# AdaLN attention block on eight cores: first two key pairs in plain fp32, contracted tile by tile as the modulated input appears

## The edit

Key pairs 0 and 1 are now both plain fp32 (pair 1 was split before). Their weights arrive in two parts, contraction tiles 0 and 1 between modulation chunks 1 and 2, tiles 2 and 3 behind chunk 3. TensorE runs their matmuls tile by tile, each as soon as its tile of `h` is there: two tiles between the sums of chunks 1 and 2, two after those of chunk 3. The queries of pairs 0 and 1 follow behind them. VectorE weighs shift and scale of chunks 1 to 3 together (256 columns, before 128), and TensorE sums the weighed chunk over partitions with two matmuls, so that its shift matmuls of chunks 1 to 3 fall away. VectorE weighs half of chunk 3 before it reads chunk 2's sums and half after. The warming matmuls rise from 20 to 26, and banks, slots and counts follow.

```diff
-WARM, WARM_TAIL = 20, 5
+WARM, WARM_TAIL = 26, 5
-STREAM_ORDER = [(j, p) for p in range(PAIRS - 1) for j in "qk"] + [("k", PAIRS - 1), ("q", PAIRS - 1)]
+EARLY = [("k", 0), ("k", 1)]
+STREAM_ORDER = (EARLY + [("q", 0), ("q", 1)] + [(j, p) for p in range(2, PAIRS - 1) for j in "qk"]
+                + [("k", PAIRS - 1), ("q", PAIRS - 1)])
...
+            def load_early(part):
+
+                tiles = slice(2 * part, 2 * part + 2)
+                for i, (_, p) in enumerate(EARLY):
+                    sp.dma_start(raw_pair[:, i, :, tiles], wk[p][:, :, tiles]).then_inc(early_in[part], 16)
...
             load_mod1(0)
             load_mod1(1)
+            load_early(0)
             load_mod1(2)
             load_mod1(3)
-            load_stream(0)
-            load_stream(1)
-            load_stream(2)
-            load_stream(3)
-            for i in range(4, STREAM):
+            load_early(1)
+            for i in range(len(EARLY), STREAM):
...
+            square_k(0)
             square_q(0)
-            hi_head(2)
-            square_k(0)
-            hi_head(3)
-            for p in range(1, PAIRS):
-                if p > 1:
+            square_k(1)
+            hi_w(2)
+            square_q(1)
+            for p in range(2, PAIRS):
+                if p > 2:
...
-            for i in range(KT):
-                if i + 1 < KT:
-                    for k in range(KT):
-                        weigh_scale(i + 1, k)
-                modulation1(i)
+            for k in range(KT):
+                weigh_chunk(1, k)
+            modulation1(0)
+            modulation1(1)
+            for k in range(KT):
+                weigh_chunk(2, k)
+            weigh_chunk(3, 0)
+            weigh_chunk(3, 1)
+            modulation1(2)
+            weigh_chunk(3, 2)
+            weigh_chunk(3, 3)
+            modulation1(3)
...
+            bias_k(0)
+            bias_k(1)
             gain_q(0)
-            bias_k(0)
-            lo_head(2)
-            lo_head(3)
+            lo_w(2)
+            gain_q(1)
...
+            def sum_chunk(i):
+                pe.wait_ge(mod1_weighed, KT * i)
                 after(pe, mod1_ready, 2 * (i - 2) + 2)
+                for m in range(2):
+                    last = mm(mod_bank[i % 2][:, m * P:(m + 1) * P], chunk_acc[i % 2][:, m * P:(m + 1) * P], ones[:], start=True, stop=True)
                 last.then_inc(mod1_mm, 1)
+
+            def early_keys(k):
+                pe.wait_ge(early_in[k // 2], 32)
+                pe.wait_ge(h_ready, k + 1)
+                for n in range(2 * len(EARLY)):
+                    last = mm(k_place(n), raw_pair[:, n // 2, n % 2, k, :], h[:, k, :], start=k == 0, stop=k == KT - 1)
+                    if n % 2 and k == KT - 1:
+                        last.then_inc(k_mm, 1)
...
-            mod1_columns(1)
-            mod1_columns(2)
-            mod1_columns(3)
-            pe.wait_ge(raw_in[0], LANDED["q", 0])
-            for k in range(KT):
-                pe.wait_ge(h_ready, k + 1)
-                for n in range(2):
-                    last = queries(n, k)
-            last.then_inc(q_mm, 1)
-            for n in range(2):
-                pe.wait_ge(head_in[0][n], 16)
-                for k in range(KT):
-                    last = mm(k_place(n), first_k[:, n, k, :], h[:, k, :], start=k == 0, stop=k == KT - 1)
-            last.then_inc(k_mm, 1)
+            sum_chunk(1)
+            early_keys(0)
+            early_keys(1)
+            sum_chunk(2)
+            sum_chunk(3)
+            early_keys(2)
+            early_keys(3)
...
+            query_pair(0)
             query_pair(1)
             pe.wait_ge(h_lo, KT)
-            key_pair(1)
             for p in range(2, PAIRS - 1):
                 query_pair(p)
                 key_pair(p)
```

More of the change, by code:

```diff
@@ L57 @@
 GATED_WO = H - 3
-STREAM_ORDER = [(j, p) for p in range(PAIRS - 1) for j in "qk"] + [("k", PAIRS - 1), ("q", PAIRS - 1)]
+EARLY = [("k", 0), ("k", 1)]
+STREAM_ORDER = (EARLY + [("q", 0), ("q", 1)] + [(j, p) for p in range(2, PAIRS - 1) for j in "qk"]
+                + [("k", PAIRS - 1), ("q", PAIRS - 1)])
 SLOT = {item: i % RAW for i, item in enumerate(STREAM_ORDER)}
-BY_HEAD = (("k", 0), ("k", 1))
-LANDED = {item: 16 * sum(SLOT[o] == i % RAW and o not in BY_HEAD for o in STREAM_ORDER[:i + 1])
+LANDED = {item: 16 * sum(SLOT[o] == i % RAW and o not in EARLY for o in STREAM_ORDER[:i + 1])
           for i, item in enumerate(STREAM_ORDER)}
@@ L117, in adaln_block @@
         raw_pair = w_raw[:, :].rearrange(pair, s=RAW, j=2, k=KT)
-        first_k = raw_pair[:, SLOT["k", 0]]
         hi_pair = w_hi[:, :].rearrange(pair, s=SPLIT, j=2, k=KT)
@@ L132, in adaln_block @@
         mod_acc = early[:, :].rearrange("p (m d) -> p m d", m=4)
-        scale_acc = [work[:, i * P:(i + 1) * P] for i in range(2)]
+        chunk_acc = [work[:, i * 2 * P:(i + 1) * 2 * P] for i in range(2)]
         squared_k = [work[:, i * 2 * S:(i + 1) * 2 * S] for i in range(2)]
@@ L161, in adaln_block @@
         raw_in = [sem(f"raw_in{i}") for i in range(RAW)]
-        head_in = [[sem(f"head_in{p}{j}") for j in range(2)] for p in range(2)]
+        early_in = [sem(f"early_in{i}") for i in range(2)]
         wv_in = [sem(f"wv_in{i}") for i in range(WV_SLOTS)]
@@ L197, in k_place @@
             j = n % 2
-            return k_bank[j if n < 2 else (n // 2 + 1) % BANKS][:, j * S:(j + 1) * S]
+            return (bank[(0, 1, 4, 5)[n]] if n < 4 else k_bank[n // 2 % BANKS])[:, j * S:(j + 1) * S]
         def q_place(n):
             j = n % 2
-            return q_bank[j if n < 2 else (n // 2 + 1) % BANKS][:, j * OWN:(j + 1) * OWN]
+            return q_bank[(n // 2 + 2) % BANKS][:, j * OWN:(j + 1) * OWN]
         def o_place(n):
@@ L218, in load_stream @@
                     held, m = STREAM_ORDER[i - RAW]
-                    if held == "k" and m:
-                        sp.wait_ge(w_lo_done, 2 * m)
+                    if held == "k" and m >= len(EARLY):
+                        sp.wait_ge(w_lo_done, 2 * m - 2)
                     elif held == "k":
-                        sp.wait_ge(k_mm, 1)
+                        sp.wait_ge(k_mm, m + 1)
                     else:
@@ L225, in load_stream @@
                 src = (wq if j == "q" else wk)[p]
-                if (j, p) in BY_HEAD:
-                    for n in range(2):
-                        sp.dma_start(raw_pair[:, i % RAW, n], src[:, n]).then_inc(head_in[p][n], 16)
-                else:
-                    sp.dma_start(raw_pair[:, i % RAW], src).then_inc(raw_in[i % RAW], 16)
+                sp.dma_start(raw_pair[:, i % RAW], src).then_inc(raw_in[i % RAW], 16)
+            def load_early(part):
+                tiles = slice(2 * part, 2 * part + 2)
+                for i, (_, p) in enumerate(EARLY):
+                    sp.dma_start(raw_pair[:, i, :, tiles], wk[p][:, :, tiles]).then_inc(early_in[part], 16)
             def load_wv(c):
@@ L265, in _ @@
             sp.wait_ge(q_mm, PAIRS)
-            sp.wait_ge(w_lo_done, H - 2)
+            sp.wait_ge(w_lo_done, H - 4)
             load_mod2(0)
@@ L311, in hi_w @@
                 nc.scalar.activation(hi_pair[:, p % SPLIT], raw_pair[:, SLOT["k", p]], ACT.Copy).then_inc(w_hi_done, 2)
-            def hi_head(n):
-                act.wait_ge(head_in[1][n % 2], 16)
-                nc.scalar.activation(hi_pair[:, 1, n % 2], raw_pair[:, SLOT["k", 1], n % 2], ACT.Copy).then_inc(w_hi_done, 1)
             def affine(k):
@@ L490, in lo_w, with weigh_chunk @@
             def lo_w(p):
-                dve.wait_ge(w_hi_done, 2 * p)
+                dve.wait_ge(w_hi_done, 2 * p - 2)
                 nc.vector.tensor_tensor(lo_pair[:, p % SPLIT], raw_pair[:, SLOT["k", p]], hi_pair[:, p % SPLIT].bitcast(F32),
                                         ALU.subtract).then_inc(w_lo_done, 2)
[L495 to L502, removed]
+            def weigh_chunk(i, k):
+                acc = chunk_acc[i % 2]
                 if k == 0:
@@ L505, in weigh_scale @@
                     after(dve, mod1_mm, i - 1 if i > 2 else 0)
-                    ins = nc.vector.tensor_scalar(acc, tile, silu[:, 2, 0:1], None, ALU.mult)
+                    ins = nc.vector.tensor_scalar(acc, mod_w1[:, i, 0], silu[:, 2, 0:1], None, ALU.mult)
                 else:
                     dve.wait_ge(mod1_weighed, KT * (i - 1) + k)
-                    ins = nc.vector.scalar_tensor_tensor(out=acc, in0=tile, scalar=silu[:, 2, k:k + 1], in1=acc, op0=ALU.mult, op1=ALU.add)
+                    ins = nc.vector.scalar_tensor_tensor(out=acc, in0=mod_w1[:, i, k], scalar=silu[:, 2, k:k + 1], in1=acc,
+                                                         op0=ALU.mult, op1=ALU.add)
                 ins.then_inc(mod1_weighed, 1)
-            for i in range(KT):
-                if i + 1 < KT:
-                    for k in range(KT):
-                        weigh_scale(i + 1, k)
-                modulation1(i)
+            for k in range(KT):
```

(54 more changed lines are left out.)

## What the kernel has to compute

```python
mod = (silu(c) @ Wmod).reshape(4, 6, 1, 512)
sa, ca, ga, sb, cb, gb = six rows of mod
ga, gb = sign(ga) * max(|ga|, 0.25), sign(gb) * max(|gb|, 0.25)
h = layernorm(x) * (1 + ca) + sa
q, k, v = h @ Wq + bq, h @ Wk + bk, h @ Wv + bv
q, k = rms_norm(q) * gq, rms_norm(k) * gk        # over all 4096
x = x + ga * (softmax(q k^T / sqrt(128)) v @ Wo + bo)
h = layernorm(x) * (1 + cb) + sb
x = x + gb * (h @ W^T + bias + LoRA(h))
```

## Baseline

| what | value |
|---|---|
| median of 3 runs | 224.48 us (223.9 to 224.55) |
| the profiled execution's own time | 224.01 us |
| span of its slowest core, core 2 | 222.2 us |
| busy share: TensorE matmul, weight load, VectorE, ScalarE | 97%, 82%, 68%, 50% |
| share of the chain of waits: TensorE, DMA, VectorE, ScalarE | 78%, 10%, 5%, 2% |
| granted TensorE clock, all cores | 1.0 |
| HBM read | 42.55 MB, 193 GB/s |

### One profiled run, no edit

The page is one execution under the profiler, slowest core; times in us unless marked ns, Lnnn a source line. Parts: engine busy times, 40 slices in busy tenths (PEclk is TensorE's granted clock), DMA queues, the critical chain, the costliest instruction groups (busy, mean ns, idle before and its releaser), DMA issues.

```text
span 222.2 us, 3976 instructions; the slowest of 8 cores (220.4 to 222.2 us)
## 1 busy us (share of the span) xinstructions
PE 214.5 (97%) x1348; PEld 183.3 (82%) x1348; DVE 150.4 (68%) x396; ACT 110.8 (50%) x253; POOL 0.9 (0%) x8
## 2 busy tenths in 40 slices
PE   6989999999999999999999999999999999997985
PEld 6979999999999999997877767676777777784865
DVE  1766856777768779837766865876868876755551
ACT  5024445553644455543965744665666665535420
POOL 1000000000000000000000000000000000000000
PEclk9999999999999999999999999999999999999999
DMA  5999898998996991097136799959644832332001
GB/s 101 294 310 357 233 313 302 254 279 287 227 336 229 293 297 75 3 220 252 47 111 171 185 220 288 316 164 329 204 102 167 305 77 69 94 94 66 31 0 47
DMA packets 17011, 43.07 MB, mean 194 GB/s; under 512 B 2144, under 2 KB 2656, under 8 KB 16352
## 3 DMA queue, kind: packets, MB, share of 16 engines
q1 hardware_dynamic: 16704, 42.74, 64.3%
q10 hardware_dynamic: 288, 0.08, 0.2%
HBM read 42.55 MB, written 0.26 MB: 193 GB/s over the span
## 4 chain that ended last, share of the span: by engine, by line
PE 78%; DMA 10%; DVE 5%; ACT 2%; issue 2%; SPq 2%; DVEq 0%; ACTq 0%
PE bank L782 19%; PE bank L840 15%; PE bank L777 13%; PE bank L896 9%; PE bank L866 5%; DMA w_raw<-wmod_late 5%; PE bank L888 5%; DMA wv_raw<-wmod_early 5%; PE bank L878 3%; PE bank L990 2%; PE bank L808 2%; PE bank L929 1%; DVE work L606 1%; PE bank L903 1%; PE bank L918 1%
## 5 line engine op out<-in xcount | busy, mean ns | idle before, releaser
L840 PE MATMUL bank<-w_hi,hcat 128*128 128x512 f32 x128 | 45.2, 434 | 0.5 <-DVE v L620 0.4
L782 PE MATMUL bank<-hcat,w_hi 128*128 128x256 f32 x240 | 44.8, 287 | 0.0
L782 PEld LDWEIGHTS bank<-hcat,w_hi 128*128 128x128 f32 x240 | 37.2, 191 | 0.0
L782 PE MATMUL bank<-hcat,w_lo 128*128 128x256 f32 x120 | 33.9, 283 | 0.0
L777 PE MATMUL bank<-h,w_raw 128*128 128x128 f32 x256 | 31.2, 275 | 0.0
L896 PE MATMUL bank<-wo_raw,oT 128*128 128x512 f32 x58 | 29.8, 595 | 0.4 <-ACT oT L402 0.4
L777 PEld LDWEIGHTS bank<-h,w_raw 128*128 128x128 f32 x256 | 30.1, 192 | 0.1
L840 PEld LDWEIGHTS bank<-w_hi,hcat 128*128 128x128 f32 x128 | 23.8, 189 | 5.6 <-DVE v L620 0.9
L606 DVE CUSTOM_DVE_ANT_0 work<-bank,rk 128x256 f32<-128x256 f32 x32 | 13.5, 423 | 18.6 <-PE bank L866 17.5
L396 ACT ACTIVATE work<-bank 128x256 f32<-128x256 f32 x32 | 12.3, 383 | 26.1 <-PE bank L878 26.1
L840 PE MATMUL bank<-w_lo,hcat 128*128 128x512 f32 x64 | 25.2, 394 | 0.0
(11 more groups left out here) (136 smaller groups left out, 277.1 us busy)
## 6 DMA issues: line engine op xcount, KB each, us to landing
w_raw<-wq SPq DMA_DIRECT2D x16, 512.0 KB, 6.2
wv_raw<-wv SPq DMA_DIRECT2D x32, 256.0 KB, 7.0
wo_raw<-wo SPq DMA_DIRECT2D x32, 256.0 KB, 3.8
w_raw<-wk SPq DMA_DIRECT2D x14, 512.0 KB, 6.7
w_raw<-wmod_late SPq DMA_DIRECT2D x4, 1024.0 KB, 7.3
wv_raw<-wmod_early SPq DMA_DIRECT2D x4, 512.0 KB, 8.7
w_raw<-wk SPq DMA_DIRECT2D x4, 256.0 KB, 12.8
w_raw<-w_ffn SPq DMA_DIRECT2D x1, 1024.0 KB, 8.2
```

What stands on the lines that cost most here:

```text
L782: last = mm(k_place(n), lhs[:, s, n % 2, k, :], hcat[:, k, rhs], start=k == 0 and i == 0, stop=k == KT - 1 and i == 2)
L840: last = mm(v_bank[t][:, :], hcat[:, k, lhs], rhs[:, s], start=k == 0 and i == 0, stop=k == KT - 1 and i == 2)
```

## Timing with the edit

The kernel now needs 0.52% more time.

The changed kernel is slower: a median of 225.36 us in 22 runs, where the kernel before took 224.20 us in 22 runs beside it. The ratio is 1.0052, with a 95% interval of 1.003 to 1.0074.

The account below looks back on a forecast made before the run. TensorE, nearly always busy from keys 2 on, was taken as the bound; last sums at 19.4 us against a break-even of 19.7 left a 0.3 us gain, possibly held back. Forecast 224.2 us, in effect no change, range 223.0 to 225.7.

Parts of the forecast that it names:

- the moment at which keys 2 begin: Start of the third key pair on TensorE, 28.43 us before; the change is worth what it does to this moment.
- the break-even: Start of the program: to lose nothing, the last modulation sums must end by 19.7 us.
- 8.7 us of work behind the last modulation sums: TensorE before keys 2: 3.45 us of keys and three times about 1.75 us of queries remain.
- the 19.4 forecast: End of the last modulation sums: 18.5 us from weighing, then reading chunk 2's sums, handoffs and two matmuls bring 19.4.
- the 0.3 us of gain: At the start of keys 2: what is left with the last sums ending at 19.4 us against 19.7.
- begin chunk 2 at 14.9 us: VectorE's start on chunk 2: the first key parts push its landing to where chunk 3 landed, 14.9 us.
- weigh chunks 2 and 3 in a row: VectorE in the start: two chunks at about 1.8 us each, one after the other, end at 18.5 us.
- The price of the weighing step: VectorE on 256 columns: estimated 0.48 us, between 0.38 at 128 and 0.75 at 512.
- the keys of pair 1 are dearer in fp32: TensorE on keys 1: plain fp32 takes 3.45 us, a split pair 2.9.
- The six more warming matmuls: TensorE at the start: about 1.5 us, delaying the transposes, but chunk 2 lands later still.
- The split of pair 2's weights: Before keys 2: now behind the keys' biases and squares, it may hold back the 0.3 us gain.
- Slow landing of the short rows: Early key parts' loads: chunks 2 and 3 come 1.5 us later, TensorE idles, time 225.8 us; slower had chance 0.27.

Follow-up runs that it names:

- all three edits: The changed kernel with 20 warming matmuls, all of chunk 3 weighed before chunk 2's sums are read, and feed-forward weights loaded at head 8 instead of 4; ratio 0.9991.

## Looking back

### Why the prediction was wrong

The changed kernel took 225.36 us for 224.20, a ratio of 1.0052 (1.003 to 1.0074). No change was forecast, 224.2 us. The main cause is the start: on the mean of the eight cores TensorE begins keys 2, the third pair of keys, from where both kernels run the same program, at 28.43 us for 27.84, 0.59 us later. A second profile with the same start, of the changed kernel with one late load moved, gave 28.54 us on its four cores at the full clock. The rest, 0.47 us on the mean core of the one profiled execution, is mostly a late wait for a load near 140 us, whose share the runs do not settle.

**What bounds the kernel.** The prediction said that the change is worth what it does to the moment at which keys 2 begin. That held for the greater part. From there to the end of the span the kernel before took 193.1 us, the kernel before with more warming matmuls 193.3, the changed kernel with 20 warming matmuls, chunk 3 weighed in one go and one late load moved 193.2, and the changed kernel as it is 193.6.

**The failed step: the break-even was read from one core.** The prediction took the start of keys 2 in the kernel before as 28.43 us, from the slowest core, and subtracted 8.7 us of work behind the last modulation sums to get 19.7 us, before which these sums had to end. The 8.7 came out at 8.75 (in the changed kernel, as the mean of its cores, from 19.68 to 28.43). But that core of the kernel before was the last of eight to reach keys 2; the others did so from 27.50 to 28.28. Their mean, 27.84, less 8.75 allows 19.1 us. The sums ended at 19.68, 0.3 us behind the 19.4 forecast. So the 0.3 us of gain stood on that core alone, where it came as 0.38, and the mean core lost 0.59: 0.6 us of the miss is the break-even and 0.3 the sums. The slowest core of one execution is slow by chance: the last to begin keys 2 was core 2 in the kernel before, core 1 in the changed kernel and core 0 in the kernel before with 26 warming matmuls.

**That 19.4 came near was in part luck.** The prediction let VectorE begin chunk 2 at 14.9 us and weigh chunks 2 and 3 in a row. It began at 14.16 as the mean of the cores, 0.7 us earlier. Then it did not weigh in a row: it stopped in the middle of chunk 3 to read chunk 2's sums, which waited behind two tiles of keys on TensorE. The two misses go against each other.

**Why the last sums end so late.** In the kernel before, TensorE did not set the pace of the start. Where the chunks had landed VectorE did: it took 1.49 us a chunk, and TensorE 1.12 where it had to catch up, so TensorE's shift matmuls lay in that shadow. On six of the eight cores VectorE waited for chunk 2 to land as well, 0.34 to 1.23 us. The rows below are VectorE on core 0 of the kernel before, reading a chunk's sums and weighing the next:

```profile
12.49 0.15 DVE L481 COPY mod<-bank 128x1 f32<-128x1 f32 x1
...
12.94 1.13 DVE L509 SCALAR_TENSOR_TENSOR work<-wv_raw,silu,work 128x128 f32<-128x128 f32 x3
13.98 0.15 DVE L481 COPY mod<-bank 128x1 f32<-128x1 f32 x1
...
14.43 1.12 DVE L509 SCALAR_TENSOR_TENSOR work<-wv_raw,silu,work 128x128 f32<-128x128 f32 x3
15.47 0.15 DVE L481 COPY mod<-bank 128x1 f32<-128x1 f32 x1
```

The change takes the shift matmuls of three chunks, about 1.06 us each, away from TensorE, which had time for them, and gives their weighing to VectorE, which had none where it set the pace (1.87 us a chunk for 1.41). It then strings the sums on TensorE behind two tiles of keys: the sums of chunk 2 are weighed at 15.65 us on core 2 and run at 16.75, behind the keys; VectorE reads them at 17.39, weighs the second half of chunk 3, and TensorE idles 1.23 us until 18.58. Each engine waits for the other in turn, on every core: VectorE 0.17 to 1.36 us for the sums of chunk 2, then TensorE 1.23 us for VectorE. From the first tile of the keys to the third this took 5.91 us on each of the eight cores. Where VectorE instead weighs chunk 3 in one go, it took 5.20 on cores on which the chunks had landed. What the move of the weighing to VectorE costs by itself was not tried.

That a busy TensorE can have time to spare is seen in the two chunks of those rows, 12.49 to 13.98 and 13.98 to 15.47 us of core 0 (the stretch and its length in us, then busy us and instructions of PE, PEld, DVE, ACT, POOL, then the granted clock, the DMA share and GB/s):

```profile
12.49:13.98 1.49, 1.49 (x14) 1.33 (x12) 1.38 (x8) 0.56 (x1) 0.00 (x0) 1.00 0.92 333
13.98:15.47 1.49, 1.38 (x11) 1.19 (x10) 1.38 (x8) 0.56 (x1) 0.00 (x0) 1.00 1.07 290
```

Matmuls fill 2.87 of 2.98 us (96%), weight loads 2.52 (85%), while 1.12 of 1.49 us a chunk (75%) are enough where TensorE catches up. The Trainium skill (Trainium Kernel Development and Optimization, Best Practices) advises to judge how far TensorE is from its roofline by its share of peak work (MFU) and the busy share of its weight loads, and not by that of its matmuls. The trace agrees in so far as the weight loads come nearer to the 75%, but they too hide part of the slack.

**The price of the weighing step** was estimated at 0.48 us on 256 columns and measured 0.483. That the keys of pair 1 are dearer in fp32 (3.45 us for 2.9, read from the kernel before) was not tried alone.

**The six more warming matmuls** were put at 1.5 us and said to cost nothing, since chunk 2 lands later. They made the row of warming matmuls 0.67 us longer on core 2 (8.12 us for 7.45). In the kernel before they cost nothing that the time shows: alone they moved the first sums by 0.90 us and the last by 0.12, and the time by a ratio of 0.9995 (0.9975 to 1.0015). The reason there is VectorE's pace, and on part of the cores the landing of chunk 2. In the changed kernel the reason given does not hold: on all eight cores VectorE had weighed chunk 2 0.3 to 1.5 us before TensorE took it up. What holds TensorE up there is the chain to the early keys; on cores 2, 5 and 6 it has no wait of its own from the warming to the sums of chunk 1, on the other five it waits for a chunk or for VectorE. So by these rows the longer warming can delay three cores at most, by about 0.7 us; what it costs stays open, as with 20 of them chunk 0 landed late on four cores.

**The split of pair 2's weights**, behind the biases and squares of the early keys, was named as what may hold the gain back, and it did. On all eight cores keys 2 begin 0.05 us after VectorE ends this split. Here are the split, the last two matmuls of the queries and the first of keys 2 on core 2 of the changed kernel:

```profile
26.77 1.23 DVE L489 TENSOR_TENSOR w_lo<-w_raw,w_hi 128x1024 fp32r<-128x1024 f32 x1 [0.80 <-ACT w_hi L311]
27.72 0.39 PE L789 MATMUL bank<-h,w_raw 128*128 128x128 f32 x2
28.05 0.51 PE L794 MATMUL bank<-hcat,w_hi 128*128 128x256 f32 x2
```

And the last five of the queries and the first of keys 2 on core 2 of the kernel before:

```profile
27.95 0.72 PE L777 MATMUL bank<-h,w_raw 128*128 128x128 f32 x5
28.43 0.36 PE L782 MATMUL bank<-hcat,w_hi 128*128 128x256 f32 x1
```

The matmuls of the queries begin 0.11 us apart, so the last one begins at 27.83 in the changed kernel and at 28.40 in the kernel before. Keys 2 follow 0.21 us behind it on every core of the changed kernel, and 0.03 on seven of the eight of the kernel before. So about 0.2 of the 0.59 us is this wait; no row lists it as one, since the last query matmul is shown as running until 28.11. It is there in the same size with all three edits, where keys 2 begin at 28.03 us, 0.2 behind the kernel before.

**Slow landing of the short rows**, named as the way to a slower time (225.8 us), is not what happened, though the time came near: the keys' first tile waited for the modulated input, not for its weights, on all eight cores, and chunk 2 was weighed before TensorE took it up.

**What was not foreseen: the late wait.** On three of eight cores of the changed kernel TensorE waited 0.92 to 1.47 us near 141 us, behind VectorE's wait of 3.25 to 3.80 us for a 1 MB load; where VectorE waited 2.8 us or less, here and in the other profiles, TensorE waited 0.43 us at most there. With the 1 MB load just ahead of it moved four heads later, VectorE's wait fell to 0.8 us or less on all cores, and the mean span of cores at the full clock was 221.50 us in one run and 221.85 in another, against 222.02 for the changed kernel and 221.32 for the kernel before. So 0.2 to 0.5 us hangs on it, and by the second run it may be nothing. Whether the change brings this wait, through the phase of the cores against one another, or one execution happened to have it, stays open: the changed kernel was profiled once with all cores at the full clock.

**The two together.** With 20 warming matmuls, chunk 3 weighed in one go and the load moved, the changed kernel began keys 2 at 28.03 us, had a mean span of 221.21 us (220.99 to 221.46), and took 224.87 us as the median of three, a ratio of 0.9991 (0.9943 to 1.0039). The interval is wide, but the mean span is no longer above that of the kernel before beside it (221.32), and 0.8 us under that of the changed kernel in its own runs. How the loss divides is known less well: about 0.6 for the start from profiles, and 0.2 to 0.5 for the late wait from spans.

### What to carry to other kernels

Read a break-even from all cores, not from the slowest one: a row of the slowest core carries its bad luck, and a change is then credited with what is only chance. Before you take work from an engine, find which engine sets the pace of that stretch: work in the shadow of another engine costs little (a start delayed by 0.90 us cost 0.12 here), and taking it away gains as little. And where early work is put in front of a sum that others wait for, count the whole loop through the other engines, as it then takes the same length on every core (5.91 us here).

### What the runs showed of the hardware

TensorE's granted clock fell to its lower level some us after long waits near the start, in three cases; after waits of 1.78 and 1.99 us, on cores 3 and 7 of the changed kernel with 20 warming matmuls, it stayed at 1.00 up to 24 us. In the changed kernel with 20 warming matmuls, core 1, TensorE stood still for 2.32 us until chunk 0 landed, worked on, and then had the granted clock of 0.50, that is 1.2 GHz, from 12 to 14 us; the stretches from 8 to 16 us:

```profile
8.00:10.00 2.00, 0.00 (x0) 0.00 (x0) 1.48 (x8) 0.20 (x1) 0.00 (x0) 1.00 0.86 249
10.00:12.00 2.00, 1.85 (x14) 1.89 (x15) 1.01 (x3) 0.00 (x0) 0.00 (x0) 0.87 0.98 332
12.00:14.00 2.00, 2.00 (x12) 2.00 (x11) 1.34 (x5) 0.00 (x0) 0.00 (x0) 0.50 1.03 355
14.00:16.00 2.00, 2.00 (x10) 1.76 (x9) 0.79 (x4) 1.07 (x2) 0.00 (x0) 0.77 1.03 296
```

The same came after waits of 2.11 us (26 warming matmuls in the kernel before, core 2) and 2.04 us (20 and chunk 3 in one go, core 3); in the last the first two tiles of keys then took 5.38 us for 3.69.
